# A graph network on one core: gathers relayed by SyncE, or waited for by the engine that reads the rows

### Which function is being tuned?

```python
deg = maximum(segment_sum(ones, dst), 1)
h = relu(layernorm(x))
x = x + segment_sum(edge_weight * h[src], dst) @ W0.T + b0
h = relu(layernorm(x))
for i in range(5):                      # convolutions
    W = (ssp(rbf(edge_weight) @ fw1[i] + fb1[i]) @ fw2[i] + fb2[i]) * C(edge_weight)
    agg = segment_sum((h @ lin1[i])[src] * W, dst) / deg
    h = layernorm(h + ssp(agg) @ lin2[i] + lin2_b[i]) * ln_g[i] + ln_b[i]
x = x + h
h = relu(layernorm(x))
x = x + segment_sum(h[src] * (tanh(h[dst] @ w_dst + h[src] @ w_src + gate_b)
                              * deg[dst] ** -0.5 * deg[src] ** -0.5 * edge_weight), dst)
h = relu(layernorm(x))
x = x + segment_sum(h[src], dst) @ W3.T + b3
```

### What does the change do?

The relays on SyncE are taken out. The engine that reads the gathered rows waits for the gathers' own semaphores, which count up through the phase: TensorE in the first phase, VectorE in the convolutions, ScalarE in the gated phase. That engine also tells GpSimd when the last rows are in (`rows_taken`), and waits for GpSimd's reset of the counters at the end of a phase. SyncE keeps the slabs, the table blocks and the dense matrix; it waits for a slab's store right behind the store's issue, instead of one group later.

```diff
+        def rows_in_of(eng):
+            def rows_in(g):
+                eng.wait_ge(gathers[g % RING], (g // RING + 1) * CH * 16 - (HALF * 16 if g == GROUPS - 1 else 0))
+            def last_rows_in():
+                eng.wait_ge(gathers_last, HALF * 16)
+                eng.sem_inc(rows_taken, 1)
+            def gathers_reset():
+                eng.wait_ge(gathers_zero, 2)
+                eng.sem_inc(gathers_zero, -2)
+            return rows_in, last_rows_in, gathers_reset
...
             @block.sync
-                def relay(g):
-                    s = g % RING
-                    sp.wait_ge(gathers[s], (g // RING + 1) * CH * 16 - (HALF * 16 if g == GROUPS - 1 else 0))
-                    sp.sem_inc(gathered[s], 1)
-                def relay_last():
-                    sp.wait_ge(gathers_last, HALF * 16)
-                    sp.sem_inc(gathered_last, 1)
-                    sp.sem_inc(all_relayed, 1)
-                def gathers_reset(): ...
                 def phase(p, tensor, store_at, slabs, load_at, end_at):
                         for g in range(GROUPS):
-                            relay(g)
                             if g == load_at:
...
                             if g in end_at:
+                                k = end_at[g]
                                 store_slab(slab_at)
-                            if g - 1 in end_at:
-                                k = end_at[g - 1]
                                 slab_stored()
                                 if k + 1 < len(slabs):
                                     slab_at = load_slab(slabs[k + 1])
...
-                        relay_last()
...
-                        gathers_reset()
                 def gated_phase(p):
                         for g in range(GROUPS):
-                            relay(g)
...
-                        relay_last()
...
-                        gathers_reset()
             @block.gpsimd
-                        pool.wait_ge(all_relayed, 1)
-                        pool.sem_inc(all_relayed, -1)
+                        pool.wait_ge(rows_taken, 1)
+                        pool.sem_inc(rows_taken, -1)
             @block.tensor
-                def rows_in(g):
-                    pe.wait_ge(gathered[g % RING], 1)
-                    pe.sem_inc(gathered[g % RING], -1)
-                def last_rows_in(): ...
+                rows_in, last_rows_in, gathers_reset = rows_in_of(pe)
...              # end of each pass of first_edges
+                        gathers_reset()
             @block.scalar
+                rows_in, last_rows_in, gathers_reset = rows_in_of(act)
                     for g in range(GROUPS):
-                        act.wait_ge(gathered[g % RING], 1)
-                        act.sem_inc(gathered[g % RING], -1)
+                        rows_in(g)
...              # end of the gated phase
+                    gathers_reset()
             @block.vector
-                def rows_in(g):
-                    dve.wait_ge(gathered[g % RING], 1)
-                    dve.sem_inc(gathered[g % RING], -1)
-                def last_rows_in(): ...
+                rows_in, last_rows_in, gathers_reset = rows_in_of(dve)
...              # end of each convolution, ahead of all_stored()
+                        gathers_reset()
```

More of the change, by code:

```diff
@@ L301, in build @@
         gathers_last = sem("gathers_last")
-        gathered = [sem(f"gathered{s}") for s in range(RING)]
-        gathered_last = sem("gathered_last")
-        all_relayed = sem("all_relayed")
+        rows_taken = sem("rows_taken")
         gathers_zero = sem("gathers_zero")
@@ L674, in _ @@
                 n_pass = sp.value_load(passes_i[0:1, 0:1], min_val=1, max_val=MAX_PASSES)
-                def relay(g):
-                    s = g % RING
-                    sp.wait_ge(gathers[s], (g // RING + 1) * CH * 16 - (HALF * 16 if g == GROUPS - 1 else 0))
-                    sp.sem_inc(gathered[s], 1)
-                def relay_last():
-                    sp.wait_ge(gathers_last, HALF * 16)
-                    sp.sem_inc(gathered_last, 1)
-                    sp.sem_inc(all_relayed, 1)
-                def gathers_reset():
-                    sp.wait_ge(gathers_zero, 2)
-                    sp.sem_inc(gathers_zero, -2)
                 def store(b, tensor):
@@ L980, in degrees @@
                         pe.matmul(deg_sum_ps, ones_bf[:, :], onehot[:, g % 2, j, :], start=(j == 0), stop=(j == CH - 1))
-                def rows_in(g):
-                    pe.wait_ge(gathered[g % RING], 1)
-                    pe.sem_inc(gathered[g % RING], -1)
-                def last_rows_in():
-                    pe.wait_ge(gathered_last, 1)
-                    pe.sem_inc(gathered_last, -1)
+                rows_in, last_rows_in, gathers_reset = rows_in_of(pe)
                 def row_sums(g, first, end):
@@ L1374, in _ @@
                             gate_weights(g, 0, HALF)
-                            act.wait_ge(gathered_last, 1)
-                            act.sem_inc(gathered_last, -1)
+                            last_rows_in()
                             gate_weights(g, HALF, CH)
@@ L1537, in stage @@
                     dve.tensor_copy(staged_src[:, s, :], src_i[:, n * CH:(n + 1) * CH]).then_inc(staged[s], 1)
-                def rows_in(g):
-                    dve.wait_ge(gathered[g % RING], 1)
-                    dve.sem_inc(gathered[g % RING], -1)
-                def last_rows_in():
-                    dve.wait_ge(gathered_last, 1)
-                    dve.sem_inc(gathered_last, -1)
+                rows_in, last_rows_in, gathers_reset = rows_in_of(dve)
                 def add_sums(g, degrees=False, rows_read=False):
```

### What did one profiled run look like?

One profiled execution on the slowest core, in us unless ns is written; L12 is line 12 of the kernel. 1 busy time (PEld: TensorE's weight loads), 2 busy tenths in 40 slices (PEclk: granted clock), 3 DMA queues, 4 the chain that ended last, 5 costly groups with the idle time before them and its releaser, 6 DMA issues. The chain is left out here.

```text
span 4019.4 us, 57932 instructions
## 1 busy us (share of the span) xinstructions
PE 2533.8 (63%) x13126; PEld 2061.2 (51%) x13126; DVE 2551.5 (63%) x8119; ACT 2160.8 (54%) x5590; POOL 2847.8 (71%) x2925
## 2 busy tenths in 40 slices
PE   1355565777757776757776567767566675356657
PEld 1344444656646655546665456555455565334434
DVE  4145555777767777767777677777678887333333
ACT  2244444666646666646665456666466655354553
POOL 5677756777757777757777677777577775577773
PEclk8555556777767777767777677777577766567668
DMA  9946752433432444233244234342333442334443
GB/s 262 372 121 159 165 117 78 101 76 97 96 80 79 101 100 103 66 87 99 69 103 97 77 83 102 101 103 64 88 86 81 102 99 56 94 117 133 118 132 108
DMA packets 363332, 439.29 MB, mean 109 GB/s; under 512 B 79644, under 2 KB 277444, under 8 KB 359776
## 3 DMA queue, kind: packets, MB, share of 16 engines
q0 software_dynamic: 93184, 191.88, 18.5%
q1 hardware_dynamic: 235818, 185.76, 18.3%
q10 hardware_dynamic: 33974, 57.75, 5.1%
HBM read 328.91 MB, written 106.27 MB: 108 GB/s over the span
## 5 line engine op out<-in xcount | busy, mean ns | idle before, releaser
L858 POOL DMA_INDIRECT rows<-table,staged_src x2912 | 2839.5, 975 | 1118.2 <-issue 780.8
L1101 PE MATMUL pD<-scatter,msg 128*128 128x80 f32 x4160 | 749.8, 356 | 393.7 <-PEq L1099 390.8
L1101 PEld LDWEIGHTS pD<-scatter,msg 128*128 128x128 f32 x4160 | 710.3, 266 | 494.4 <-issue 491.8
L1093 PE MATMUL pC<-fw,hidden 128*128 (+1 forms) x4160 | 778.5, 359 | 240.7 <-PEq L1091 239.8
L1241 ACT ACTIVATE scatter<-onehot,c_e 128x80 f32<-128x80 bf16 x2080 | 549.9, 346 | 625.7 <-ACTq L1239 625.5
L1093 PEld LDWEIGHTS pC<-fw,hidden 128*128 128x128 f32 x4160 | 725.5, 268 | 279.4 <-issue 279.2
L1530 DVE TENSOR_SCALAR onehot<-lanes,dst_rel 128x80 bf16<-128x80 f32 x2912 | 555.4, 283 | 31.7 <-DVEq L1401 31.6
L992 PE MATMUL pD<-scatter,rows 128*128 128x80 f32 x1664 | 330.3, 381 | 271.1 <-PEq L976 216.5
L992 PEld LDWEIGHTS pD<-scatter,rows 128*128 128x128 f32 x1664 | 316.0, 291 | 293.1 <-issue 293.0
L1739 DVE TENSOR_TENSOR msg<-msg,rows 128x512 f32<-128x512 f32 x520 | 337.3, 689 | 104.4 <-DVEq L1541 97.9
L1275 ACT ACTIVATE hidden<-hidden 128x512 f32<-128x512 f32 x520 | 327.5, 630 | 63.6 <-ACTq L1166 3.6
(11 more groups left out here) (275 smaller groups left out, 2638.0 us busy)
## 6 DMA issues: line engine op xcount, KB each, us to landing
rows<-table,staged_src POOLq DMA_INDIRECT x2912
score<-adj SPq DMA_DIRECT2D x26, 1637.5 KB
adj<-score SPq DMA_DIRECT2D x26, 1637.5 KB
adj<-x SPq DMA_DIRECT2D x5, 8400.0 KB, 65.5
basis<-basis_d ACTq DMA_DIRECT2D x130, 256.0 KB, 2.8
deg<-adj SPq DMA_DIRECT2D x8, 1536.0 KB, 6.7
hidden<-adj SPq DMA_DIRECT2D x9, 1024.0 KB
basis<-adj SPq DMA_DIRECT2D x17, 512.0 KB, 6.3
```

The costliest lines, as they stand in the source:

```text
L858: pool.indirect_dma_start(out=rows[:, s, j, 0:width], out_offset=None, in_=tab[:, :], in_offset=bass.IndirectOffsetOnAxis(ap=staged_src[:, ...
L1093: mm = pe.matmul(filt_ps[h][:, c * D:(c + 1) * D], hidden[:, strip(g, h), c * P:(c + 1) * P], fw2[:, l, :], start=True, stop=True)
L1101: mm = pe.matmul(sum_ps, msg_of(g, h)[:, c * D:(c + 1) * D], scatter[:, g % 2, HALF * h + c, :], start=(h == 0 and c == 0), stop=(h == 1 a ...
```

### What were the times without the change?

| what | value |
|---|---|
| median of three runs | 4021.72 us (4018.67 to 4029.48) |
| the profiled execution, its own time | 4021.23 us |
| its span | 4019.4 us |
| granted TensorE clock, mean | 0.699 |
| TensorE busy with products | 2533.8 us (63%) |
| VectorE busy | 2551.5 us (63%) |
| ScalarE busy | 2160.8 us (54%) |
| GpSimd busy | 2847.8 us (71%), 2839.5 us of it in 2912 indirect DMAs (L858) |
| idle before those DMAs | 1118.2 us, 780.8 us of it between one and the next |
| gather queue (q0) | 93184 packets in all, 191.88 MB |
| SyncE's queue, waiting in the relay (L679) | 2462.0 us |
| SyncE's queue, waiting for node rows (L692) / a full slab (L709) / the slab's store (L714) | 802.7 / 154.0 / 80.1 us |

### What did the forecast say?

Consumers, not gathers, were taken to end the first phase; in the convolutions GpSimd's gather pace, so only tails counted. Gains of 44 + 8 + 2 = 54 us took 4022 to 3968 us, range 3952 to 3990.

### Faster or slower?

The kernel now needs 1.4% less time.

The changed kernel takes 3966.82 us (median of three runs, 3961.33 to 3971.33) against 4021.72 us: a ratio of 0.9861, 95% interval 0.9837 to 0.9884. The execution shown here took 3961.33 us, with a span of 3959.4 us; it is the fastest of the three.

What follows compares the result with a forecast made beforehand.

Steps and rivals of the forecast that it cites:

- a wait at the start of the first edge phase: First edge phase: TensorE waits 48.71 us behind SyncE's fill issue, not for rows; direct waits were to gain 44 us.
- stores at the ends of the convolutions: Convolution tails: without relays the last slab's store goes out a group or more sooner, gaining 8 us over four tails.
- semaphore hops and a counter reset: Semaphore hops and SyncE's counter reset at the phase ends: about 2 us gained.
- the phase's end: First edge phase: the last gather would end at 559 us and its rows land 3 to 4 us later.
- the gain of a tail: Convolutions: VectorE's 3.85 us wait behind the last slab's store would shrink; 8 us claimed over four such tails.
- The other side: Earlier slab transfers and fills delay first-phase rows, or waits or resets cost 2 us in seven phases: 4036 us; slower: 0.03.

### Why the prediction came out right, and where its terms were off

The time was forecast at 3968 us and measured at 3966.82. The forecast added up three gains: 44 us for a wait at the start of the first edge phase, 8 us for stores at the ends of the convolutions, and 2 us for semaphore hops and a counter reset. On a chip where single parts were put back into the changed kernel, they measured 37.4, 14.2 and 6.6 us by the medians. The two mechanisms were right; that the sum came out within 2 us is in part luck, as the first term was too large there and the other two too small.

**The main cause: SyncE could not relay while it issued the fills.** In the kernel before, SyncE waited for each group of eight gathers and signalled the engine that reads the rows (a relay). The forecast said that TensorE's first product over gathered rows waited 48.71 us not for rows but for SyncE, which stood in program order behind the issue of five 8.4 MB fills from 58.88 to 145.08 us. That was right. With direct waits the product started at 95.85 us instead of 145.35, and the first phase took 543.5 us instead of 583.1. With the relays removed in that phase alone it took 543.8 us; with the changed kernel's TensorE made to wait, before one group only, until the fills were issued, the product was back at 145.37 us, the gap at the phase's end back at 54.48 us, and the time at 0.9961 of the kernel before, where the changed kernel has 0.9861. The rows had indeed landed: by 97 us the gather queue had moved 1389 packets, 43 gathers. From 60 to 97 us, beside fills that kept the DMA engines full (busy share 1.03), it moved 941 packets, 29 gathers, as many as GpSimd issued in that time. The Trainium skill, page "DMA: Bandwidth & Descriptors", section "Queues, rings and completion order", says that each DMA engine goes round its queues packet by packet; these 29 gathers are in line with it.

**The size of that term: 44 us forecast, 37.4 to 45.9 us measured.** The first phase is 39.6 us shorter in the profile of the changed kernel. Without the relays in that phase alone the time fell by 45.9 us (38 to 52), in another set of runs; the hold put back cost 37.4 us in a third set. So the 44 us lie within what was measured, but the step behind them that failed is the phase's end. The forecast let the last sums follow the last gather by 3 to 4 us, for which it named no row. In the changed kernel they start at 568.02 us, 10.4 us after the last gather's end (556.66 + 0.95 us). TensorE waited 5.26 us for the rows of the group before, which were released at 554.82 us, 7.2 us after that group's last gather (546.68 + 0.94). The phase's last slab store (a slab is a part of the dense adjacency matrix, 1637.5 KB) was issued at 546.64 us. From 546 to 560 us the DMA engines were full (busy share 1.02), and the median gather issued there landed after 6.4 us, where that of the whole execution lands in 2.5 us. That it was the store that held the rows is likely, but was not isolated in this phase. The wait moves from one execution to another: in another profile of the same kernel it was 9.99 us, and the phase took 548.8 us. Without relays in the first phase alone TensorE waited 2.75 us for the last group instead, and the last sums still started 9.6 us after the last gather.

**The slab stores in the convolutions: 8 us forecast, 9.3 to 14.2 us measured.** The mechanism was right, and shown in three of the five convolutions. A relay made SyncE store the last slab only when the rows of group 49 (of 0 to 51) had landed, and the store then met the rows of group 50. VectorE waited 3.85, 4.54 and 4.70 us for them in the first, second and fourth convolution before; in the first they came 15.4 us after the store's issue. Freed of the relay the store went out some 11 us earlier in the phase (504.9 us after the first gather against 516.0, in the second convolution), the wait was 0.17 us there, and the pause of GpSimd between two phases fell from 19 to 23 us to 17 to 20. With the relay put back at the four slab groups alone, group 50 waited 5.10 us again, and the five convolutions took 2829.0 us instead of 2810.2 on the same chip; the time rose by 14.2 us by the medians and 9.3 us by the ratios, whose intervals just overlap, so the times alone do not exclude 8 us. The pauses show the term that was mis-sized, the gain of a tail: the forecast counted 2 us for each of four, from a single tail's wait of 3.85 us, and the first four pauses fell by 3.0, 5.4, 2.0 and 6.4 us, 16.8 us in all. (With the relay put back they were 12.3 us longer than in the changed kernel beside it.) In the third convolution VectorE had not waited for group 50; its pause fell all the same, from 19.07 to 17.08 us, and no run isolates why. The fifth, which has no such wait either, has a pause that moves between 57.5 and 60.6 us in two profiles of the same kernel.

**The rest: 2 us forecast, 6.6 us measured.** A kernel with the held start and the slab relays both put back is 6.6 us below the kernel before (ratio 0.9982, interval 0.9973 to 0.9991). It has none of the relays at the other groups. Which of these relays, the counter reset or the order of SyncE's remaining work gives the 6.6 us was not isolated. Spread over 364 groups it is 18 ns each, so a relay on its own was nearly free here; what cost time was what stood before it in SyncE's program.

**The other side did not come.** The forecast had named slab transfers that go out earlier and delay rows, and resets that hold the consumers, with 4036 us. A part of the first was there: the 5.26 us at the first phase's end, and in the convolutions the earlier store met group 49, for whose rows VectorE waited up to 2.8 us in the profiles without the slab relays. No phase became longer.

### What carries over to other kernels?

An engine that passes on signals does so in its program order: look at what stands in front of each signal, large DMA issues above all (48.71 us of TensorE's time here), before counting the price of the hop itself. A wait whose data has long landed shows in the trace as a release at the moment at which the relaying engine finishes something unrelated: in the kernel before at 145.35 us, 0.3 us after the last fill was issued. When such a relay is removed, transfers that it happened to delay go out earlier too; where they now meet the end of a phase, in which nothing hides a late row, is worth as much attention as the hop.

### What did the runs show of the hardware?

Issuing a DMA is not always short. The five fills of 8400 KB each took SyncE 86.20 us to issue before and 95.91 us after the change; before, the median was 23.0 us to issue one and 65.5 us from issue to landing. The Trainium skill, page "DMA: Bandwidth & Descriptors", section "Issuing engines are not separate DMA queues", calls the time to start a DMA usually small beside the DMA itself; here it was a third of it, and the measurement decides.

A slab store of 1637.5 KB delayed the small gathers issued around it. Rows of the next group were released 15.4 us after the store's issue before the change (1141.05 to 1156.43 us), and 15.3 us after it in the run with the slab relays put back (1663.78 to 1679.10 us). That was 7.6 and 7.8 us after the group's last gather had started (1148.82 and 1671.31 us), against 2.5 us for the median gather of the changed kernel. Beside the fills the gathers kept their rate, 29 moved and 29 issued from 60 to 97 us; how late each of them landed is not shown there.
